# Message layers: a projection with 128 stationary columns, the output product placed by itself, and a new order on ScalarE and GpSimd

**Profile.** The page is one execution under the profiler, slowest core; times in us unless marked ns, Lnnn a source line. Parts: engine busy times, 40 slices in busy tenths (PEclk is TensorE's granted clock), DMA queues, the critical chain, the costliest instruction groups (busy, mean ns, idle before and its releaser), DMA issues.

```text
span 492.5 us, 7295 instructions; the slowest of 8 cores (486.2 to 492.5 us)
## 1 busy us (share of the span) xinstructions
PE 437.3 (89%) x2666; PEld 157.6 (32%) x2666; DVE 393.1 (80%) x404; ACT 247.6 (50%) x444; POOL 219.0 (44%) x312
## 2 busy tenths in 40 slices
PE   2788999999997969789899989999999998998883
PEld 1123233333232324223233423333333322432232
DVE  5698899989989899879989372878555379899886
ACT  3013234555463247667686577666766533443323
POOL 1443489788785277968002000001014015698451
PEclk9997799999999999999999999999999999999995
DMA  5730000000000000000000000000000000000001
GB/s 96 202 116 7 13 11 8 16 11 11 17 8 9 1 1 2 1 0 1 0 1 0 1 0 1 1 0 1 1 0 8 9 4 12 11 9 15 4 0 43
DMA packets 12490, 8.06 MB, mean 16 GB/s; under 512 B 10272, under 2 KB 11296, under 8 KB 12456
## 3 DMA queue, kind: packets, MB, share of 16 engines
q1 hardware_dynamic: 11672, 6.20, 4.9%
q0 software_dynamic: 352, 1.08, 0.7%
q10 hardware_dynamic: 432, 0.33, 0.5%
HBM read 4.72 MB, written 0.52 MB: 11 GB/s over the span
## 4 chain that ended last, share of the span: by engine, by line
PE 54%; DVE 26%; issue 9%; ACT 5%; POOL 4%; DMA 2%; ACTq 0%; DVEq 0%; POOLq 0%
PE wide L1068 20%; DVE pairs L597 18%; PE sums_b L455 8%; PE wide L408 4%; PE sums_b L1087 3%; PE side L1087 3%; DVE pairs L853 3%; PE misc L336 2%; POOL pool_tile L865 2%; PE misc L373 2%; PE misc L478 2%; ACT pool_tile L1075 2%; DMA rows<-in_row_pack 2%; DVE pairs L1033 1%; PE side L408 1%
## 5 line engine op out<-in xcount | busy, mean ns | idle before, releaser
L597 DVE TENSOR_TENSOR pairs<-wide,c_neg 128x1024 f32<-128x1024 f32 x141 | 165.8, 1215 | 19.5 <-PE wide L408 18.4
L1068 PE MATMUL wide<-pairs,w 128*128 128x512 f32 x256 | 121.7, 609 | 1.4 <-ACT pool_tile L1075 1.2
L455 PE MATMUL sums_b<-pairs,windows 128*32 128x512 f32 x768 | 105.7, 624 | 0.9 <-DVE pairs L597 0.7
L1033 DVE TENSOR_TENSOR pairs<-p,q 128x2048 f32<-128x2048 f32 (+1 forms) x33 | 75.7, 2309 | 35.4 <-PE wide L1068 25.3
L1075 ACT ACTIVATE pool_tile<-wide,cols 128x1024 f32<-128x1024 f32 x64 | 70.9, 1114 | 39.2 <-PE wide L1068 38.6
L408 PE MATMUL wide<-spread,sel 64*128 64x512 bf16 x296 | 57.2, 400 | 20.2 <-DVE pairs L597 14.9
L1068 PEld LDWEIGHTS wide<-pairs,w 128*128 128x128 f32 x256 | 44.9, 189 | 70.2 <-issue 67.0
L597 DVE TENSOR_TENSOR pairs<-side,c_neg 128x1024 f32<-128x1024 f32 x40 | 48.7, 1217 | 18.2 <-PE side L408 18.2
L548 ACT ACTIVATE r_sb<-sums_b,block_of 128x128 f32<-128x128 f32 x92 | 26.3, 368 | 60.1 <-PE sums_b L455 60.1
L853 DVE TENSOR_TENSOR pairs<-p,wide 128x2048 f32<-128x2048 f32 x19 | 42.3, 2277 | 1.0 <-ACT wide L823 1.0
L865 POOL TENSOR_TENSOR pool_tile<-p,q 128x2048 f32<-128x2048 f32 x11 | 39.7, 3621 | 7.1 <-PE sums_b L882 3.7
(11 more groups left out here) (201 smaller groups left out, 555.1 us busy)
## 6 DMA issues: line engine op xcount, KB each, us to landing
spread<-parts SPq DMA_DIRECT2D x142, 16.0 KB
w<-in_mats SPq DMA_DIRECT2D x1, 768.0 KB, 9.4
rows<-in_row_pack SPq DMA_DIRECT2D x1, 640.0 KB, 7.6
adj_rows<-in_adj_rows_d POOLq DMA_DIRECT2D x1, 512.0 KB, 4.2
adj_loops<-in_adj_diag POOLq DMA_DIRECT2D x1, 512.0 KB, 5.3
x<-in_x_nodes SPq DMA_DIRECT2D x1, 512.0 KB, 8.6
x_t<-in_x_feats SPq DMA_DIRECT2D x1, 384.0 KB, 8.1
adj_blocks<-in_adj_cross SPq DMA_DIRECT2D x1, 320.0 KB, 5.8
```

What stands on the lines that cost most here:

```text
L455: m = nc.tensor.matmul(near_sums[32 * q:32 * q + 32, :], windows[:, s % 4, q, 32 * k:32 * k + 32], pairs[:, pairs_slot(s, k), at * CH:(at ...
L597: nc.vector.tensor_tensor(pairs[:, pairs_slot(s, k), b * 2 * CH:(b + 1) * 2 * CH].rearrange("p (h i d) -> p h i d", h=2, d=D), near_bank(n ...
L1033: nc.vector.tensor_tensor(out_of[:, rows_of], a[:, rows_of], c[:, rows_of], ALU.add) \
L1068: m = nc.tensor.matmul(wide[h][:, c * CH:(c + 1) * CH], w[:, W2C, :], forms[:, form_slot("l2", tile), (2 * h + c) * CH:(2 * h + c + 1) * C ...
```

**Starting point.**

| | before |
|---|---|
| median of 3 runs | 493.61 us (491.53 to 495.49) |
| the profiled execution's own time | 494.29 us |
| its span on the slowest core | 492.5 us |
| spans of the 8 cores | 486.2 to 492.5 us |
| TensorE busy | 437.3 us (89%) |
| VectorE busy | 393.1 us (80%) |
| ScalarE busy | 247.6 us (50%) |
| GpSimd busy | 219.0 us (44%) |
| chain that ended last | TensorE 54%, VectorE 26%, issue 9% |

**Computes.**

```python
# layer 0: two message passes over each graph of 64 nodes, width 128
ai = einsum('bnd,od->bno', h, wi); aj = einsum('bnd,od->bno', h, wj)
m  = relu(ai[:, :, None, :] + aj[:, None, :, :] + b1)      # every pair (i, j)
m  = einsum('bijd,od->bijo', m, w2) + b2
h  = h + (m * adj_mask[..., None]).sum(axis=2)
# layer 1: attention over pairs; layer 2: pair MLP with layer norm, weighted sum over j
# layer 3: graph convolution; each of the four layers ends in x = layernorm(x + layer(x))
```

**Modification.** The turned input is copied by ScalarE to `xt_near` with each graph's 64 columns twice, for every step from 2 on, so that one product of 128 stationary columns gives c in both halves of the partitions. Before, four products of 64 columns did that, and only steps 8 to 15 had this copy. The output product moves from part 1 to part 2 and waits for the copy of c of the next projection. ScalarE copies a and c ahead of the output. GpSimd splits a ahead of the join.

```diff
-        xt_near = sb("xt_near", [P, 4, P])
+        xt_near = sb("xt_near", [P, 4, 2 * P])
@@ near_project
-            nc.tensor.matmul(near_p[:, 0:P], near_xt(s), wi, start=True, stop=True)
-            for_both_parities(near_p[:, P:3 * P], near_xt(s), wj).then_inc(near["ac_filled"], 1)
+            if s < 2:
...
+            nc.tensor.matmul(near_p[:, 0:P], xt_near[:, s % 4, N:N + P], wi, start=True, stop=True)
+            for b in range(2):
+                m = nc.tensor.matmul(near_p[:, (b + 1) * P:(b + 2) * P], xt_near[:, s % 4, b * P:(b + 1) * P], wj,
+                                     start=True, stop=True)
+            m.then_inc(near["ac_filled"], 1)
@@ near_output
             pe.wait_ge(near["rt_out"], s + 1)
+            pe.wait_ge(near["c_out"], min(s + 5, NEAR if l2b(s) else NEAR_L0))
@@ near_pe
-            if k == 1 and s - 2 >= first:
+            if k == 2 and s - 2 >= first:
                 near_output(pe, s - 2)
@@ near_copy_xt
-            nc.scalar.copy(xt_near[:, s % 4, :], near_t).then_inc(near["xt_out"], 1)
+            nc.scalar.copy(xt_near[:, s % 4, :].rearrange("p (b r n) -> p b r n", b=2, r=2),
+                           near_turned(s).rearrange("p (b n) -> p b n", b=2).unsqueeze(2).to_broadcast([P, 2, 2, N])) \
+                .then_inc(near["xt_out"], 1)
@@ near_act_turn
-            if NU <= s + 3 < NEAR_L0:
+            if s + 3 < (NEAR if l2b(s) else NEAR_L0):
                 near_copy_xt(act, s + 3)
@@ near_pool
+            if s + 2 < last:
+                near_split(g_eng, s + 2)
             if s - 2 >= first:
                 near_join(g_eng, nc.gpsimd, s - 2)
-            if s + 2 < last:
-                near_split(g_eng, s + 2)
@@ the ScalarE program, both step loops
+                near_act_in(act, s)
                 near_act_out(act, s)
-                near_act_in(act, s)
```

More of the change, by code:

```diff
@@ L350, in near_blocks, with near_turned @@
             return (w_blocks if l2b(s) else adj_blocks)[:, s % NU, :]
-        def near_xt(s):
-            return xt2[:, s % NU, :] if l2b(s) else xt_near[:, s % 4, :] if s >= NU else x0_t[:, s, :]
+        def near_turned(s):
+            return near_t if NU <= s < NEAR_L0 else (xt2 if l2b(s) else x0_t)[:, s % NU, :]
         def near_turn(pe, s):
@@ L364, in near_project @@
             wi, wj, _ = near_weights(s)
[L365 to L370, removed]
+            if s == 0:
+                pe.wait_ge(loaded["x_first"], 16)
+            after(pe, near["xt_out"], s - 1)
             after(pe, near["rt_out"], s - 3)
             after(pe, near["c_out"], s)
-            nc.tensor.matmul(near_p[:, 0:P], near_xt(s), wi, start=True, stop=True)
-            for_both_parities(near_p[:, P:3 * P], near_xt(s), wj).then_inc(near["ac_filled"], 1)
+            if s < 2:
+                nc.tensor.matmul(near_p[:, 0:P], x0_t[:, s, :], wi, start=True, stop=True)
+                for_both_parities(near_p[:, P:3 * P], x0_t[:, s, :], wj).then_inc(near["ac_filled"], 1)
+                return
+            nc.tensor.matmul(near_p[:, 0:P], xt_near[:, s % 4, N:N + P], wi, start=True, stop=True)
[3 more added lines that the diff above has]
+            m.then_inc(near["ac_filled"], 1)
         def near_bank(n):
@@ L513, in near_copy_xt @@
         def near_copy_xt(act, s):
-            act.wait_ge(near["t_filled"], s - NU + 1)
+            if l2b(s):
+                act.wait_ge(l2["lin_out"], 3 * ((s % NU) // GU) + 1)
+            elif s >= NU:
+                act.wait_ge(near["t_filled"], s - NU + 1)
+            elif s == 2:
+                act.wait_ge(loaded["x_feats"], 16)
             after(act, near["ac_filled"], s - 3)
-            nc.scalar.copy(xt_near[:, s % 4, :], near_t).then_inc(near["xt_out"], 1)
+            nc.scalar.copy(xt_near[:, s % 4, :].rearrange("p (b r n) -> p b r n", b=2, r=2),
+                           near_turned(s).rearrange("p (b n) -> p b n", b=2).unsqueeze(2).to_broadcast([P, 2, 2, N])) \
+                .then_inc(near["xt_out"], 1)
         def near_copy_ac(act, s):
@@ L1433, in _ @@
             near_copy_ac(act, 1)
+            near_copy_xt(act, 2)
             for s in range(3):
@@ L1520, in _ @@
                     l2_sum_act(act, 0, misc)
+                if tile == TILES + 7:
+                    near_copy_xt(act, NEAR_L0)
+                    near_copy_xt(act, NEAR_L0 + 1)
                 if tile == TILES + 9:
@@ L1530, in _ @@
                     near_window(act, NEAR_L0 + 2)
+                if tile == TILES + 14:
+                    near_copy_xt(act, NEAR_L0 + 2)
                 l2_square(act, tile, 1)
@@ L1541, in _ @@
                 near_act_sums(act, s)
-                near_act_out(act, s)
                 if s == NEAR_L0 + 1:
@@ L1548, in _ @@
                     near_act_in(act, s)
+                near_act_out(act, s)
                 if s == NEAR_L0 + 2:
```

**Outcome.** The edit cost 1.8% of the run time.

The changed kernel takes 502.10 us (median of 5 runs, 501.86 to 503.27) against 493.61 us: the ratio is 1.0175, with a 95% interval of 1.0149 to 1.0201. It is slower by 8.5 us, outside the predicted range of 485.5 to 495.5 us.

A forecast was written before the change was run, and what follows sets the result against it. TensorE and VectorE were taken to hold each other up in turn; gains of 2.0 us, 1.0 us and a few tenths in two-bank steps, some 3.3 us, gave 490.3 us, range 485.5 to 495.5.

The forecast's parts named there:

- The block of small products in part 1: TensorE's 1.43 us of small products in inner steps: 0.42 us shorter without the output, VectorE's wait 0.97 to 0.4 or 0.55 us.
- The four steps without statistics: Inner steps 6 to 9, where VectorE takes no statistics: the full 0.5 us gained in each, 2.0 us.
- The c projection: In TensorE's small products: four instructions of 128 columns for eight of 64, 0.59 us, about the same or at most 0.15 us less.
- The later join: GpSimd's join behind the split: new x near 444.1 instead of 441.92, VectorE waiting about 1.2 us, much of it replacing another wait.
- the old wait: VectorE's idle 0.97 us behind TensorE's small products, once in an inner step of the kernel before.
- seven steps: Steps 10 to 13 and 19 to 21, with statistics: about 0.15 us gained in each, 1.0 us.
- Part 2 has room for the output product: In part 2 of the step, TensorE is ahead of VectorE by more than the output product's 0.42 us.
- The strongest way to the other side: Statistics wait not absorbed: 0.9 us net in seven steps and steps 18, 22; about 499 us; slower by over 1%: 0.11.

**Why the prediction was wrong.**

The prediction was 490.3 us, the measurement 502.1 us. The main cause is the new order on GpSimd: it splits a (five operations) before it joins the new x, and VectorE, which takes the statistics of x in the middle of a step, waits for it. With the two blocks swapped back and all else of the change kept, the kernel took 488.45 us, 13.65 us less.

- **The block of small products in part 1 gets shorter without the output product and VectorE's wait behind it falls: right.** It was said to fall from 0.97 us to between 0.4 and 0.55 us; it fell to 0.15 to 0.41 us. The four steps without statistics went from 8.98 to 8.42 us, 2.2 us together, where 2.0 us were forecast. With the join put back the same held in the steps with statistics (9.17 to 8.61 us each), and the kernel was faster than before.

- **The c projection saves at most 0.15 us: the term was mis-sized.** With the projection alone changed, each inner step was 0.34 us shorter, and the kernel took 488.39 us against 494.01 us of the kernel before beside it. Only 0.14 us of a step came from the c products (0.59 to 0.45 us), as the prediction had it. The other 0.20 us came from the unchanged a product ahead of them, which took 0.42 us from its load to the next when products of 64 columns followed and 0.22 us when products of 128 columns followed. The trace shows the 0.42 us also for the output product, which is followed by spreads of 64 rows, and the c products took 0.65 us with those spreads behind them and 0.45 us with the output behind them. The Trainium skill (TensorEngine Tiling, Key Properties) says that changing the tiling mode, not just the tile, drains TensorE; this trace agrees, with 0.20 us for each such change behind a product of 128 columns. What the change back from 64 to 128 columns costs is part of the 0.59 us, and no row separates it.

- **The later join costs VectorE little, as it replaces the old wait: this is the step that failed.** The prediction saw the wait (about 1.2 us) and its steps, and then counted on TensorE's running ahead to absorb it, a charge of 0.35 us for each of seven steps, 2.45 us. Measured, the swap costs 13.65 us in the changed kernel. There are three reasons. First, the wait does not replace the one behind the block. VectorE left its old wait, arrived at the statistics earlier, and met an x that was no earlier: 1.71 us in step 10. Behind a wait for x of 1.73 us, on a core at full clock, it still waited 0.41 us for the next block, no less than the 0.35 us that it waits there with the join put back. In the kernel before, which still had the old wait, the same swap made VectorE wait 0.72 us for x and again 0.97 us for the next block, and cost 5 us in all (498.98 against 494.01 us). Second, TensorE can be ahead by three banks only. VectorE's wait became TensorE's waits of 1.12 and 0.74 us, so nothing was absorbed. Third, on most cores TensorE's granted clock fell to the lower of its levels.

- **The clock was not in the sum at all.** On core 0 of the changed kernel TensorE was busy 2.14 us of the 4 us from 116 us on; the granted clock was 0.87 in that stretch and 0.70 in the next, part of it at 1.2 GHz, while two products took 0.80 instead of 0.49 us. On core 6 of the same run, whose clock stayed at 1.00 there, steps 10 to 13 took 38.83 us together; on core 0, with two such falls, 41.15 us; with the join put back, 34.71 us; before the change, 36.95 us. So of the 6.4 us by which GpSimd's order lengthens these four steps on core 0, 4.1 us came with the waits themselves and 2.3 us with the clock. Against the kernel before, where the shorter block pays 2.2 us of it, 4.2 us are lost. The Trainium skill (TensorE: Matmul & The Clock Gate, "What's actually happening") says that the gate is set by how busy TensorE has been recently and that activity releases it; this trace agrees in that each fall read here came behind a stretch of waits. But core 6 had the same waits of TensorE in step 10 (1.14 and 0.74 us) and no fall.

- **Part 2 has room for the output product: right in the inner steps, and missed at the end of the pass.** With ScalarE's new order it is worth another 0.22 us for each inner step (8.64 to 8.42 us). But in steps 14 and 15 the copy of the output stands ahead of work for the next layer on ScalarE, which waited 1.99 us for it in step 14: these steps are 1.10 and 1.21 us longer without any fall of the clock, a cost that the prediction put at nothing. TensorE's pause in step 14 grew with it, from 1.32 to 1.99 us. The clock fell behind it on five of eight cores with the join put back and on seven of eight in the changed kernel, where step 14 took 14.7 to 16.3 us instead of 13.2 us; it fell on no core behind the pause of 1.32 us. With the join put back, moving the output left the kernel where the projection alone had put it, 488.45 and 488.39 us.

- **The strongest way to the other side was named, and its mechanism is the one measured.** It gave about 499 us (its own terms, 8.1 us against 2 us, add up to 499.7 us), from an unabsorbed wait of 0.9 us net in nine steps. Its nearness to 502.1 us is partly luck: at full clock steps 10 to 13 were only 0.47 us longer each than before the change, and the clock and steps 14 and 15, which it lacked, made up the rest. Its chance, 0.11, was far too low: no row had been shown for the claim that TensorE would absorb the wait, whereas the wait itself could be read from the rows of the join, the split and the statistics.

The statistics taken one or two parts later, with GpSimd's new order kept, gave 493.4 us. This confirms that VectorE's wait for x is the link. It recovers 8.7 of 13.65 us. Of the rest, 2.5 us stand in the two steps where the next norm leaves no room to take the statistics later (0.83 and 1.63 us on core 0); the other 2.5 us were not followed.

**What to carry to other kernels.**

When a change removes one wait of an engine in a loop, look for the next thing that engine waits for: it will arrive there earlier by what was gained, and what was delayed by the same change meets it there. Price a delayed result by its consumer's new time, not its old one, and say in how many buffers the engines can be apart before the wait is passed on. Where TensorE is near its limit, keep products of one shape next to each other, and count what its pauses may do to its clock: here a fall behind one cost up to 3.2 us.

**What the runs showed of the hardware that had not been expected.**

- A product of 128 x 128 took 0.22 us from its load to the next load when a product of the same shape followed, and 0.42 us when one of 64 columns or of 64 rows followed.
- TensorE's clock fell behind stretches in which it was not wholly idle. With the join ahead of the split again, step 14 took 13.17 us on core 0, whose clock stayed at 1.00, and 16.34 us on core 3, whose rows around the same pause of 2.00 us were these:

```profile
144.00:148.00 4.00, 2.16 (x14) 0.64 (x14) 3.76 (x6) 2.01 (x7) 2.39 (x5) 1.00 0.00 0
148.00:152.00 4.00, 3.74 (x21) 1.70 (x21) 2.04 (x2) 0.70 (x2) 0.73 (x2) 0.71 0.02 4
152.00:156.00 4.00, 4.00 (x15) 1.15 (x14) 1.41 (x2) 0.96 (x2) 0.00 (x0) 0.50 0.00 0
```

The two cores run the same program in nearly the same rhythm (TensorE busy 2.20 and 2.16 us in the first of these stretches). That one kept its clock and the other ran at 1.2 GHz shows that such a pause is a chance for a loss, here of 3.2 us, and not a fixed cost. What decides between them was not tried.
